# Releasing the loads of x by the first feed-forward product in place of the second residual

**Profile.** How to read it: one execution, slowest core, us unless ns; L and a number is a source line. 1 busy time by engine, 2 the same in 40 slices (tenths; PEclk the granted TensorE clock), 3 DMA queues, 4 the chain that set the end, 5 groups by cost and what they waited for, 6 DMA issues and landing times. The chain is left out here.

```text
span 4766.3 us, 226415 instructions
## 1 busy us (share of the span) xinstructions
PE 4007.7 (84%) x99554; PEld 2499.5 (52%) x99554; DVE 3250.6 (68%) x12790; ACT 2926.5 (61%) x4823; POOL 2773.3 (58%) x1847
## 2 busy tenths in 40 slices
PE   0789888888888888888888888889988899356998
PEld 0455555555555555545555555555555555136766
DVE  0587777777777777767777777777777787126333
ACT  4576666676666766757667676666666666002443
POOL 2476766676666767766677776677776777100000
PEclk9999999999998999989999999899999999666999
DMA  9222222222222222222222222222121221773999
GB/s 286 99 94 92 90 78 92 94 94 87 78 93 93 94 94 91 95 73 94 94 91 95 87 88 85 93 59 58 59 59 59 59 59 48 223 256 116 340 340 336
DMA packets 288669, 549.52 MB, mean 115 GB/s; under 512 B 17552, under 2 KB 231856, under 8 KB 273008
## 3 DMA queue, kind: packets, MB, share of 16 engines
q1 hardware_dynamic: 285648, 521.93, 33.1%
q10 hardware_dynamic: 288, 13.11, 1.3%
q0 software_dynamic: 1792, 0.52, 0.2%
HBM read 358.27 MB, written 176.16 MB: 112 GB/s over the span
## 5 line engine op out<-in xcount | busy, mean ns | idle before, releaser
L706 DVE SCALAR_TENSOR_TENSOR act_h<-bank,rstd,ffn_b 128x64 f32<-128x64 f32 x4096 | 808.8, 275 | 587.9 <-PE bank L772 587.3
L492 POOL TENSOR_TENSOR rstd<-vare,minus_half 128x16 f32<-128x16 f32 x256 | 744.3, 2908 | 766.8 <-DVE vare L697 766.8
L772 PE MATMUL bank<-xt,conv_w 64*32 64x512 f32 (+1 forms) x18432 | 1079.0, 602 | 19.1 <-issue 17.9
L506 POOL TENSOR_TENSOR act_f<-act_h 128x1024 f32<-128x1024 f32 x256 | 599.5, 2364 | 423.5 <-ACT act_h L603 423.5
L772 PEld LDWEIGHTS bank<-xt,conv_w 64*32 64x32 f32 x18432 | 436.7, 107 | 557.9 <-issue 526.5
L585 ACT ACTIVATE hid<-bank,conv_b 128x512 f32<-128x512 f32 x256 | 161.9, 684 | 781.6 <-PE bank L772 781.6
L684 DVE BATCH_NORM_STATS2 stats<-x1t 128x6 f32<-128x64 f32 x4096 | 543.0, 211 | 97.9 <-ACT x1t L598 94.2
L506 POOL TENSOR_TENSOR x1f<-x1t 128x1024 f32<-128x1024 f32 x256 | 600.2, 2365 | 0.0
L772 PE MATMUL bank<-xw,g 64*64 64x64 f32 x16384 | 358.2, 235 | 245.4 <-issue 230.4
L496 POOL TENSOR_TENSOR prob<-prob,rden 128x512 f32<-128x512 f32 x512 | 517.4, 1038 | 17.6 <-DVE rden L677 17.6
L772 PEld LDWEIGHTS bank<-xw,g 64*64 64x64 f32 x16384 | 312.8, 147 | 409.0 <-issue 408.6
(11 more groups left out here) (144 smaller groups left out, 6816.7 us busy)
## 6 DMA issues: line engine op xcount, KB each, us to landing
xt<-in_x SPq DMA_DIRECT2D x240, 640.0 KB, 5.0
out<-stage SPq DMA_DIRECT2D x256, 512.0 KB, 8.0
xg<-in_x SPq DMA_DIRECT2D x96, 1024.0 KB, 8.4
mode_columns<-zs SPq DMA_DIRECT2D x512, 80.0 KB
work<-mode_columns SPq DMA_DIRECT2D x40, 1024.0 KB, 10.8
xs<-in_x SPq DMA_DIRECT2D x8, 4096.0 KB, 18.4
w<-in_w ACTq DMA_DIRECT2D x2, 6400.0 KB, 54.4
xt<-in_x SPq DMA_DIRECT2D x8, 1152.0 KB, 5.4
```

The costliest lines, as they stand in the source:

```text
L492: pool.tensor_tensor(rstd[:, q], vare[:, q], minus_half[:], ALU.pow).then_inc(rstd_ok[q], 1)
L506: pool.tensor_tensor(dst[:, k], src[:, 0], src[:, 1], op).then_inc(done[k], 1)
L706: last = v.scalar_tensor_tensor(out=act_h[:, q, h, a * C:a * C + C], in0=bank[B_F[q][a]][:, h * C:h * C + C], scalar=rstd[:, q, h, a:a + 1 ...
L772: return p.matmul(o, l, r, start=start, stop=stop, skip_group_check=True)
```

**Timings so far.**

| | before |
|---|---|
| median of the runs | 4733.54 us |
| the profiled execution's own time | 4768.47 us |
| span of its profile | 4766.3 us |
| PE, DVE, ACT, POOL busy | 84%, 68%, 61%, 58% of the span |
| mean granted TensorE clock | 0.933 |
| DMA queue q1 (data) | 521.93 MB, 33.1% of the 16 engines |
| DMA queue q8 (instruction) | 764 packets, 12.52 MB |
| `xg` load, median from issue to landing | 8.4 us |
| `xt` load, median from issue to landing | 5.0 us |

**Computes.**

```python
qw, kw, vw = (to_windows(q), to_windows(k), to_windows(v))       # 8x8 windows of 1x1 convolutions of x
attn = softmax(einsum('ntc,nsc->nts', qw, kw) * SCALE)
ow = einsum('nts,nsc->ntc', attn, vw)
gap = x.mean(axis=(2, 3))                                        # gate from the whole image
gate = sigmoid(relu(gap @ se1_w.T + se1_b) @ se2_w.T + se2_b)
attn_out = conv1x1(from_windows(ow, B, H, W), out_w, out_b) * gate[:, :, None, None]
ms = conv1x1(relu(conv3x3(x, ms1_w) + ms1_b), ms2_w, ms2_b)      # nine taps
x1 = x + attn_out + ms
h = gelu(layernorm(x1) @ fc1_w.T + fc1_b)
x2 = x1 + h @ fc2_w.T + fc2_b
x_ht = dht_2d(x2)                                                # layer 1: only 20 x 20 modes are used
y = gaussian_smoothing_4d(dht_2d(place(compl_mul2d(x_ht, w1))) / (H * W))
return y * (abs(fftfreq(W)) <= 0.25)
```

**Modification.** SyncE's wait ahead of the two loads of `xt` is on another semaphore. `x1_ok[1]` reaches c1 when VectorE has finished the second residual of the strip before; `f_ps[0]` reaches c1 when TensorE, within the present strip, has finished the first half of the feed-forward product of the strip before, which stands directly ahead of the nine taps. Since SyncE goes in order, the `xg` load and the four stores of the same strip come behind this wait too.

```diff
                 c2, c1, _, _ = counts(sp, n1)
                 if until >= 2:
                     if since >= 1:
-                        sp.wait_ge(x1_ok[1], c1)
+                        sp.wait_ge(f_ps[0], c1)
                     if s == STRIPS - 1:
                         load(following, 0, 1 - par)
```

**Outcome.** New time over old: 1.0096, so slower.

The changed kernel takes 4775.74 us, the median of 4 runs (4766.51 to 4779.71), against 4729.86 us before (4 runs, 4722.65 to 4733.78): a ratio of 1.0096, 95% interval [1.0075, 1.0117]. It is about 46 us slower.

The account below looks back on a forecast made before the run. One chain was taken to bound each strip: TensorE's products through the taps, relu, attention, residual, next scores. From 4729.86 us, -62 us (strips with xg) and -80 us (last pair), about -140 us, gave 4590 us; range 4450 to 4800 us.

Parts of the forecast that it names:

- the price of TensorE's wait for the relu: TensorE's wait for the relu behind ScalarE's sum of late xg: plus 2.55 us in the 96 strips with xg.
- the relu was forecast 12.2 us behind the release of the loads: On ScalarE, the relu stands behind the 2.1 us sum of xg: free 12.2 us after the release, against 8.9 before.
- TensorE's stops without a visible releaser: TensorE gaps after loads are issued: most expected to go, minus 3.2 us a strip, minus 2.5 in the last pair.
- the 3.2 of the sum: Gain per strip with xg from TensorE's gaps going: 3.2 us, set against plus 2.55 us for late xg.
- -62 us: Net over the 96 strips with xg: 96 x (2.55 - 3.2) us, late xg against fewer TensorE gaps.
- The last pair, forecast at -80 us: The 32 strips without xg: TensorE's gaps shrink by 2.5 us each, 32 x -2.5 = -80 us.
- the gaps are waits for instructions: TensorE's gaps, 3.2 us a strip, read as waiting for its own instructions, on their own DMA queue, behind the loads.
- `xt` has slack: xt loads, moved 12.8 us later, land about when GpSimd's windows copy begins, which has slack; no cost counted.
- a way to the other side: If gaps don't come from the loads, only late xg remains: +245 us, about 4980 us; slower overall given 0.23.

**Why the prediction was wrong.**

Forecast was 4590 us, a gain of 140 us; measured was a loss of 46 us. Main cause of the loss: the `xg` load was moved along with the `xt` loads, and ScalarE sums `xg` ahead of the relu that TensorE waits for. With `xg` alone issued ahead of the new wait the kernel takes 4423.47 us, and its strips with `xg` 28.1 us instead of 31.7: the late `xg` costs 3.6 us in each of 96 strips, about 345 of the 352 us by which the two kernels differ. With every load left where the change put it and only ScalarE's sum set behind the relu, the kernel takes 4554.59 us, 221 us less.

- The main step that failed is the price of TensorE's wait for the relu: "plus 2.55 us in the 96 strips". The wait itself was right: the relu was forecast 12.2 us behind the release of the loads and comes after 12.0 us (feed-forward product ended at 2020.04, relu at 2032.02), and TensorE's wait measures 2.6 us (57.8 us in 22 strips). But the price counted the idle time alone. Behind it the granted clock is 0.50, and from the relu to the residual 6.21 us pass (2032.02 to 2038.23) where before it was 5.25 us (2007.31 to 2012.56). 2.6 + 1.0 is close to the 3.6 us that the kernel with `xg` issued ahead shows, 1.05 us a strip or 100 us above the forecast.
- The second step that failed is the gaps: TensorE's stops without a visible releaser were put at 3.2 us a strip with `xg`, and most of them were to go once the loads move under the taps. That they shrink was right, "most" was not. Per strip with `xg` they went from 3.4 us (76.3 us in 700 us, strips of 31.1 us, where the forecast had 29.6) to 1.8 us, and to 1.5 us with `xg` out of the way; with small loads in the old place they fell from 3.4 to 1.7 us. About half of them stay.
- Yet the move is worth 3.0 us a strip with `xg` in the traces (31.1 to 28.1 with `xg` out of the way), or some 2.7 us, an estimate, with 0.3 us a strip taken off because the profiled execution of before took 39 us more than the median. That this is near the 3.2 of the sum is luck: some 1.9 us are shorter gaps, and the rest goes with TensorE's clock, which the sum left out on this side too. Behind a gap of before the granted clock is 0.50, and its mean over 300 to 1000 us is 0.95 before and 1.00 with `xg` out of the way. The rows give the granted clock as the third number from the end; first 2026 to 2028 us of before, then 300 to 1000 us of before and of the kernel with `xg` issued ahead:

```profile
2026.00:2028.00 2.00, 2.00 (x84) 2.00 (x79) 1.93 (x7) 1.59 (x4) 1.34 (x1) 0.50 0.45 102
...
300.00:1000.00 700.00, 618.33 (x16648) 376.57 (x16632) 525.23 (x2126) 481.63 (x725) 483.97 (x318) 0.95 0.28 91
...
300.00:1000.00 700.00, 658.47 (x18547) 405.44 (x18545) 584.81 (x2375) 535.83 (x808) 539.62 (x353) 1.00 0.30 100
```

- So the strips with `xg` lost 0.6 us in the traces (3.6 - 3.0) where 0.65 us of gain was forecast: +56 us for -62 us. Two larger terms were set against each other, and a miss of 1 us in one turned the sign.
- The last pair, forecast at -80 us, gave -50 us in the traces, 1.6 us a strip for 2.5: here too gaps remain (36.7 us in 700 us, from 61.3).
- The whole miss is 186 us. With the same 0.3 us a strip taken off before, it adds up, as an estimate: 100 us from the price of the wait, about 45 us from the gaps of the strips with `xg`, and about 40 us from those of the last pair.
- That the gaps are waits for instructions was an inference in the forecast; the trace bears it out. In the instruction queue pass 764 transfers of 12.52 MB (16.4 KB each), and 197 of 201 gaps of before end 1.15 to 1.65 us behind the end of one. The Trainium skill, "Runtime: NRT & Kernel Launch", section "Instruction fetch mechanics", says that instructions come in 16 KiB blocks by a DMA queue of the sequencer's own, and that crossing a block is mostly hidden; the block size agrees with the 16.4 KB here, and "mostly hidden" fits most transfers (685 of them in 300 to 3900 us of before, 201 gaps) but not the 377 us that the gaps take, up to 3.9 us each in 2000 to 2700 us.
- That `xt` has slack was nearly right: GpSimd's windows copy waits for it 3.2 us in 700 us.

The forecast had named a way to the other side: only a late `xg`, at 2.55 us in 96 strips or 245 us, if the gaps did not shrink. The late `xg` was the right mechanism, too small by the clock; the gaps did shrink.

**What to carry to other kernels.**

When a wait on an in-order DMA queue is moved, list every transfer issued behind it and look for each one's first consumer: here the transfer that mattered was not the one the wait guarded. Price an idle TensorE by the wait and by the slower clock behind it, read from the stretch after a wait of that length in the same trace. A load whose consumer is an accumulation for much later work can go ahead of the wait by a whole strip: that alone turned a loss of 1% into a gain of 6.6%. Where an engine stops without a visible releaser, compare the ends of its stops with the transfers of the instruction queue.

**What the hardware showed.**

Loads at 369 to 427 GB/s did not slow the taps: 144 matmuls took 8.01 us with them and without them. TensorE's gaps with no visible releaser sit at fixed instructions, end 1.15 to 1.65 us behind a transfer of 16 KB in the instruction queue (197 of 201 before), and stretch from 0.40 us with the DMA quiet to 3.14 us at the same instruction while loads pass at 426 GB/s. With the loads cut to 0.4 MB 1.7 us a strip still remained, behind the same queue; why these transfers come late without the loads was not tested.
